# A pairwise-bilinear recommender tower: slots and batched products on two 64x128 tiles, sums on four 128x32 tiles

## The chip, the cores and the metric

The kernel runs on one core of one Trainium2 chip. The metric is the device time of one launch in microseconds. The kernel before was timed three times: median 808.88 us, lowest 808.47, highest 809.74. The profile is of another execution, with tracing on.

## What is computed

Cut to what matters:

```python
e = stack([tbl_f[ids[:, f]] for f in range(32)], axis=1)   # 2048 x 32 x 64
rows, cols = triu_indices(32, k=1)                         # 496 pairs
p, q = e[:, rows, :], e[:, cols, :]
pij = einsum('bpe,dpe,bpd->bp', p, kernel, q)              # kernel: 64 x 496 x 64
z = pij @ W.T + b                                          # 496 -> 256
h = relu(concat([z, dense_ctx], 1) @ W_top1 + b_top1)      # 272 -> 512
h = relu(h @ W_top2 + b_top2)                              # 512 -> 256
y = h @ W_top3                                             # 256 -> 1
```

All of it is fp32. The kernel multiplies W into W_top1 first (the "fold"), so that the 496 pair values and the 16 dense values go through one combined matrix straight to the 512 outputs of the first layer.

## The kernel before, in words

The batch of 2048 is worked in four chunks of 512 rows. The 32 fields are 16 "doubles" of two fields, 128 partitions each. A **slot** (L765) is one pair of doubles (m, j), which holds four pairs of fields: eight matmuls of 64x32 weights, one for each row half and column quarter of the array, stream 512 columns of double m into two PSUM banks (L775). VectorE multiplies the two banks by double j into two blocks of `prod` (L656, `multiply`). Four of a chunk's 92 slots are "within" slots, which pair the fields inside their doubles and are multiplied by four smaller instructions (L653). Two slots make a **quad** of four blocks. A quad is reduced over partitions by `sum_quad` (L806): eight matmuls, again of 64x32 tiles, of a selector `row_sel` (one column of ones in zeros) against `prod`, which add one row for each pair of fields into two PSUM banks of `sums` (L818). There are 46 quads in a chunk, 32 to a group; SUM_LAG units after its last slot a quad is summed.

128 of the pairs are **batched** (L781): the embeddings are the weights and the kernel's slice is streamed (L789, eight 64x32 tiles, 32 batches in a chunk); VectorE multiplies (L667), and ScalarE adds up 64 elements at a time, 16 instructions for a batch (L586, `reduce`). At the end of a chunk `join` (L795) turns these sums with 32 matmuls of 128x32 tiles into the same two banks (L801), and ScalarE copies the banks out (L556, `group_out`). SyncE then writes the dense features into the spare rows of `sums_sb`.

The **layers** of a chunk are run during the next chunk, two outputs at a time, after the slots in LAYERS (L861, whole-array 128x128 matmuls, 4 terms for each output of the first layer). Those of the last chunk stand at the end: `begin` runs the first terms of four outputs while the last copies are under way. Turns (L747) are transposes by TensorE; most doubles of chunks 1 to 3 are transposed by VectorE instead ("squares", L677). The first three doubles of chunk 0 are looked up by one-hot matmuls of 128x32 tiles (L702). POOL gathers the rows by indirect DMA (L501), paced by the count of slots done.

The order on every engine comes from one list, `program()` (L221): slots and batches in a planned order, with the sums, join, reduces, layers and turns put in by lags and places. TensorE, VectorE and ScalarE each walk that list in order. Slots, batches, turns and the layers' banks share a ring of three pairs of PSUM banks (RING, `ring_free`): TensorE may be three units ahead of VectorE. `prod` holds three quads, so VectorE waits for the sum three quads back.

A matmul of fp32 is two MATMUL records in the trace, each with its own weight load. A slot, a batch or a quad's sum is 16 records before.

Of the kernel before, what the change touches and what calls it, by code (L numbers as in the profile page):

```python
# [8 lines left out]
EMB = 64  # L9
# [6 lines left out]
P = 128  # L16
# [57 lines left out]
GROUP_QUADS = 32  # L74
HALVES = 2
QUARTER = 32
NGROUPS = -(-NQUADS // GROUP_QUADS)

RING = 3
SUM_LAG = 4  # L80
# [6 lines left out]
REDUCE_HOLD = 1  # L87

# [10 lines left out]
LAYERS = (10, 21, 25, 38)  # L99


FIRST_BATCH_FROM, FIRST_BATCH_EVERY = 12, 2.5
# [22 lines left out]
BEGUN_TERMS = HALVES  # L125
# [44 lines left out]
def batched_row(m, c):  # L170

    half, n = divmod(((m - BATCHED_ROWS_OF[0]) * 2 + c) * BATCHED_FIELDS, 4 * BATCHED_ROWS)
    return half, n // BATCHED_ROWS * 32 + BATCHED_AT + n % BATCHED_ROWS


def sum_rows():
    rows = [0] * (NSUMS * P)
    for n in range(NBLOCKS):
        quad = n // 4
        for half, pair in enumerate(block_pairs(n)):  # L180
            rows[(quad // GROUP_QUADS * HALVES + half) * P + n % 4 * 32 + quad % GROUP_QUADS] = pair_index(*pair)
    for m in BATCHED_ROWS_OF:
        for c in range(2):
            half, row = batched_row(m, c)
            for r in range(BATCHED_FIELDS):
                rows[(NSUMS - HALVES + half) * P + row + r] = pair_index(2 * BATCH_DOUBLES[0] + r, 2 * m + c)
    return rows
# [28 lines left out]

def last_slot_of_quad(quad):
# [3 lines left out]
def program():  # L221
# [4 lines left out]
    for at, (kind, i, which) in enumerate(ALL_UNITS):  # L226
# [62 lines left out]
def build(nc, moved, tables, ids, looked_ids, dense_t, k_slots, w_cols, l0_b, w_top1, b_top1, w_top2, b_top2, w_top3, out):  # L289
# [6 lines left out]
    with ExitStack() as ctx:  # L296
# [15 lines left out]
        batch_sums = sb("batch_sums", [P, 4, HALVES, P])  # L312
        ids_sb = sb("ids_sb", [P, BATCH // P, NUM_FIELDS], i32)
        ident = sb("ident", [P, P])
        row_sel = sb("row_sel", [P, 63])
# [29 lines left out]
        sums = psum("sums", [P, HALVES, COLS])  # L345
# [74 lines left out]
        def _(sp):  # L420
# [34 lines left out]
            for i in range(NCHUNKS):  # L455
# [55 lines left out]
        def _(act):  # L511
# [16 lines left out]
            for b in range(8):  # L528
                row = 32 * (b % 4) + SPARE_AT
                weights.append((w_comb_sb[row:row + SPARE, NSUMS - HALVES + b // 4, :],  # L530
# [45 lines left out]
            def reduce(i, m, t, c):  # L576
# [6 lines left out]
                half, row = batched_row(m, c)  # L583
# [352 lines left out]
```

## Time and profile before

| what | value |
|---|---|
| median of 3 runs | 808.88 us (808.47 to 809.74) |
| profiled execution: span of the core | 1143.7 us |
| profiled execution: own time beside the span | none listed |
| TensorE busy, matmul records | 1035.1 us, 11668 |
| VectorE busy, instructions | 653.4 us, 620 |
| ScalarE busy, instructions | 543.7 us, 4163 |
| POOL busy, instructions | 466.5 us, 494 |
| granted TensorE clock, mean | 0.939 |

The page lists no time of the profiled execution but its span, which is 335 us more than the median of the runs without a profile. A duration of a single instruction can be read from it; a total has to be read stretch by stretch. The views are: busy times by stretch; the timeline (start, length, engine, line, how many records, and in brackets the idle time before them and who ended it); and the waits (who waited for whom, total us, times, the longest). PE is the matmuls, PEld the weight loads. In a shape such as 64*32 the first number is the rows of the tile, the second its columns.

### The profile page before, as it was taken

Reading aid. Unit: us, or ns where it says so; the run is one execution under the profiler, and the core shown is the slowest. Engines: PE = TensorE matmul, PEld = TensorE weight load, DVE = VectorE, ACT = ScalarE, POOL = GpSimd, SP = SyncE. Lnnn points to the kernel's source line nnn. Section 1 sums busy time; section 2 is a strip of 40 time slices with the busy share of each in tenths; the row PEclk is TensorE's granted clock in tenths of the full one; section 3 lists DMA queues with packets and bytes.
Section 4 is the critical chain, followed back from the end, with each engine's and each line's share of the span. In section 5 each row is a group of like instructions: output and inputs, shape, how many; then the busy total and the mean of one; then the engine's idle time right before and its main releaser. Section 6 shows DMA issues by size and latency. Waiting matters only on the chain.

```text
span 1143.7 us, 29606 instructions
## 1 busy us (share of the span) xinstructions
PE 1035.1 (91%) x11668; PEld 365.4 (32%) x11668; DVE 653.4 (57%) x620; ACT 543.7 (48%) x4163; POOL 466.5 (41%) x494
## 2 busy tenths in 40 slices
PE   6896899959899899999899979999889999999998
PEld 2321332203333333333323323333333333333333
DVE  4361663605555545565555554556556596789990
ACT  0000554505555314665556501366555662599992
POOL 6527225265555554455554555445555400000000
PEclk9896898859998899999999999999999899999999
DMA  7701001022122132022121015101521003100000
GB/s 207 289 10 27 10 13 20 11 60 40 20 39 58 38 76 55 18 47 49 40 58 37 20 22 110 20 17 34 107 46 23 18 3 75 22 3 3 3 3 2
DMA packets 115263, 50.04 MB, mean 44 GB/s; under 512 B 85362, under 2 KB 104562, under 8 KB 114612
## 3 DMA queue, kind: packets, MB, share of 16 engines
q1 hardware_dynamic: 97048, 28.99, 10.6%
q0 software_dynamic: 15616, 16.02, 7.1%
q10 hardware_dynamic: 2460, 3.15, 0.9%
q8 instruction: 91, 1.49, 0.6%
q14 instruction: 48, 0.39, 0.1%
HBM read 38.67 MB, written 9.45 MB: 42 GB/s over the span
## 4 chain that ended last, share of the span: by engine, by line
PE 81%; issue 10%; DVE 6%; another core or an unknown queue 1%; DMA 0%; ACT 0%; DVEq 0%
PE bilinear L775 39%; PE sums L818 15%; PE bilinear L789 14%; PE bilinear L861 8%; DVE prod L656 3%; PE bilinear L702 3%; DVE prod L653 1%; DVE batch_prod L667 1%; PE sums L801 1%; PE bilinear L747 1%; PE bilinear L717 1%; DMA batch_prod<-table 0%; PE sums L717 0%; PE bilinear L712 0%
## 5 line engine op out<-in xcount | busy, mean ns | idle before, releaser
L775 PE MATMUL bilinear<-emb_t,k_sb 64*32 64x512 f32 x5888 | 594.0, 617 | 44.3 <-issue 30.2
L586 ACT ACTIVATE batch_prod<-batch_prod 128x64 f32<-128x64 f32 x2048 | 490.4, 242 | 283.9 <-DVE batch_prod L667 231.8
L656 DVE TENSOR_TENSOR prod<-bilinear,emb_t 128x1024 f32<-128x1024 f32 x352 | 418.8, 1216 | 265.9 <-remote 158.8
L501 POOL DMA_INDIRECT emb<-table,ids_sb x360 | 340.1, 945 | 346.1 <-PE bilinear L775 129.3
L586 ACT ACTIVATION_READ_ACCUMULATOR batch_prod<-batch_prod 128x1 f32 x2048 | 384.7, 188 | 5.4 <-issue 5.1
L818 PE MATMUL sums<-prod,row_sel 64*32 64x512 f32 x2944 | 294.3, 614 | 7.2 <-issue 4.4
L775 PEld LDWEIGHTS bilinear<-emb_t,k_sb 64*32 64x32 f32 x5888 | 161.8, 108 | 370.0 <-issue 306.0
L789 PE MATMUL bilinear<-k_sb,emb_t 64*32 64x512 f32 x2048 | 236.0, 606 | 31.9 <-issue 28.6
L667 DVE TENSOR_TENSOR batch_prod<-bilinear,emb_first 128x1024 f32<-128x1024 f32 x128 | 155.7, 1216 | 140.4 <-remote 126.2
L501 POOL DMA_INDIRECT emb_first<-table,ids_sb x128 | 125.8, 983 | 96.3 <-PE bilinear L775 42.4
L818 PEld LDWEIGHTS sums<-prod,row_sel 64*32 64x32 f32 x2944 | 91.8, 110 | 120.6 <-issue 101.3
L789 PEld LDWEIGHTS bilinear<-k_sb,emb_t 64*32 64x32 f32 x2048 | 57.9, 107 | 156.3 <-issue 123.6
L545 ACT ACTIVATE emb_t<-bilinear 128x512 f32<-128x512 f32 (+1 forms) x22 | 15.7, 713 | 97.9 <-PE bilinear L747 45.8
L861 PE MATMUL bilinear<-sums_sb,w_comb_sb 128*128 128x512 f32 x128 | 56.8, 598 | 0.0
L653 DVE TENSOR_TENSOR prod<-bilinear,emb_t 64x512 f32<-64x512 f32 x64 | 44.1, 689 | 20.8 <-remote 18.8
L567 ACT ACTIVATE h_sb<-bilinear,b_comb_sb 128x512 f32<-128x512 f32 x16 | 11.0, 688 | 86.4 <-PE bilinear L861 55.9
L702 PE MATMUL bilinear<-prod,batch_prod 125*32 125x512 f32 x192 | 32.5, 642 | 11.5 <-issue 11.1
L556 ACT ACTIVATE sums_sb<-sums 128x512 f32<-128x512 f32 x16 | 8.7, 594 | 64.6 <-PE sums L801 45.5
L861 PEld LDWEIGHTS bilinear<-sums_sb,w_comb_sb 128*128 128x128 f32 x128 | 23.7, 190 | 32.5 <-issue 30.6
L861 PE MATMUL bilinear<-h_sb,w_sb 128*128 128x512 f32 x64 | 28.4, 597 | 0.0
L677 DVE STREAM_TRANSPOSE emb_t<-emb 128x512 f32<-128x512 f32 x36 | 25.2, 701 | 0.2
L702 PEld LDWEIGHTS bilinear<-prod,batch_prod 125*32 125x32 f32 x192 | 9.5, 115 | 34.0 <-issue 30.4
(34 smaller groups left out, 125.3 us busy)
## 6 DMA issues: line engine op xcount, KB each, us to landing
moved<-emb SPq DMA_DIRECT2D x36, 256.0 KB
emb<-moved SPq DMA_DIRECT2D x144, 64.0 KB
emb<-table,ids_sb POOLq DMA_INDIRECT x360
emb_first<-table,ids_sb POOLq DMA_INDIRECT x128
k_sb<-k_slots SPq DMA_DIRECT2D x2, 896.0 KB
k_sb<-k_slots SPq DMA_DIRECT2D x1, 1600.0 KB
batch_prod<-table ACTq DMA_DIRECT2D x6, 250.0 KB
k_sb<-k_slots SPq DMA_DIRECT2D x1, 1408.0 KB
```

What stands on the lines that cost most here:

```text
L501: nc.gpsimd.indirect_dma_start(fields_of(i, j, t)[:, f % 2, :], None, tables[f], bass.IndirectOffsetOnAxis(ap=ids_sb[:, start + t, f:f + 1 ...
L545: nc.scalar.activation(emb_t[:, j:j + several, 0:n], bilinear[:, bank:bank + several, 0:n], ACT.Copy).then_inc(s_emb_t, 1)
L586: last = nc.scalar.activation(products, products, ACT.Copy, accum_out=batch_sums[:, t, half, row + f:row + f + 1])
L653: last = nc.vector.tensor_tensor(prod[rows, at + half, 0:n], bilinear[rows, bank + half, 0:n], emb_t[by, double, 0:n], ALU.mult)
L656: last = nc.vector.tensor_tensor(prod[:, at:at + 2, 0:n], bilinear[:, bank:bank + 2, 0:n], emb_t[:, j:j + 1, 0:n].to_broadcast([P, 2, n]), ...
L667: nc.vector.tensor_tensor(batch_prod[:, use % BATCH_PRODS, :, :], bilinear[:, bank:bank + 2, :], first.to_broadcast([P, 2, COLS]), ALU.mul ...
L677: nc.vector.transpose(emb_t[:, j, :], emb[:, at, :, :, :].rearrange("p t f e -> p (t f e)")).then_inc(s_squares, 1)
L702: last = nc.tensor.matmul(bilinear[col:col + QUARTER, bank, :], tables_sb[0:TABLE_PARTS, f, k, e:e + QUARTER], one_hot[0:TABLE_PARTS, n % ...
L775: last = nc.tensor.matmul(bilinear[col:col + QUARTER, bank + row // EMB, 0:n], k_sb[row:row + EMB, operand, col:col + QUARTER], emb_t[row: ...
L789: last = nc.tensor.matmul(bilinear[col:col + QUARTER, bank + row // EMB, :], emb_t[row:row + EMB, m, t * P + col:t * P + col + QUARTER], k ...
L818: last = nc.tensor.matmul(sums[32 * b:32 * b + 32, half, 0:n], row_sel[rows, 31 - pos:63 - pos], prod[rows, at + b, 0:n], start=pos == 0, ...
L861: last = nc.tensor.matmul(layer_bank(i, k)[0:weights.shape[1], 0:n], weights, x, start=term == 0, stop=term == LAYER_TERMS[k] - 1)
```

## The change

It puts each slot (except the within slots) and each batch on two tiles of 64 rows and 128 columns: two matmuls, 4 records, in place of eight matmuls, 16 records. A quad's sum becomes four matmuls of 128x32 tiles, 8 records, into one bank: `row_sel` now has two columns (ones in the upper half, ones in the lower half), so that a block gives two rows. A group is 16 quads in one bank; there are three such groups and a fourth for the batched pairs alone. Two quads are summed at each visit, three units after the second's last slot. The join becomes four whole-array transposes into the batched pairs' own bank, directly behind the last slot; the last two quads follow it. The copies out are one bank each, four in a chunk as before. The dense rows take four DMAs in place of eight, `begin` runs three terms in place of two, and LAYERS and the first chunk's batch pace are moved. ScalarE no longer waits for the constants, `batch_sums` is half as large and not cleared. The terms of a layer's output stay four.

```diff
@@ -71,13 +71,21 @@
 NBLOCKS = len(BLOCKS)
 NQUADS = NBLOCKS // 4
 assert NBLOCKS % 4 == 0 and 2 * NBLOCKS + BATCHED == 496
-GROUP_QUADS = 32
+GROUP_QUADS = 16
 HALVES = 2
 QUARTER = 32
-NGROUPS = -(-NQUADS // GROUP_QUADS)
+VISIT_QUADS = 2
+assert GROUP_QUADS % VISIT_QUADS == 0 and NQUADS % VISIT_QUADS == 0
+NSUMS = 4
+GROUP_OF = [0, 1, 3]
+BATCH_GROUP = 2
+DENSE_GROUP = 3
+assert len(GROUP_OF) == -(-NQUADS // GROUP_QUADS)
 RING = 3
-SUM_LAG = 4
+SUM_LAG = 3
 PROD_BLOCKS = 12
 PROD_QUADS = PROD_BLOCKS // 4
 BATCH_PRODS = 3
@@ -86,6 +94,8 @@
 REDUCE_HOLD = 1
+JOIN_AT = NSLOTS - 1
 TURNS_EARLY = {86: 3, 90: 5}
...
@@ -96,10 +106,10 @@
 MOVED_EARLY = 11
-LAYERS = (10, 21, 25, 38)
-FIRST_BATCH_FROM, FIRST_BATCH_EVERY = 12, 2.5
+LAYERS = (9, 17, 22, 29)
+FIRST_BATCH_FROM, FIRST_BATCH_EVERY = 12, 2.4
 BATCH_FROM, BATCH_EVERY = 12, 2.3
@@ -110,19 +120,16 @@
-BATCHED_AT = NQUADS - (NGROUPS - 1) * GROUP_QUADS
-BATCHED_ROWS = BATCHED // (HALVES * 4)
-SPARE_AT = BATCHED_AT + BATCHED_ROWS
+SPARE_AT = HALVES * (NQUADS % GROUP_QUADS)
 SPARE = 32 - SPARE_AT
-assert HALVES * 4 * SPARE == DENSE and BATCHED_ROWS % BATCHED_FIELDS == 0
-NSUMS = NGROUPS * HALVES
+assert 4 * SPARE == DENSE and BATCHED == P
 LAYER_TERMS = [NSUMS] * 4 + [4] * 2 + [2]
 NOUTS = len(LAYER_TERMS)
 H1_OUTS, H2_OUTS = 4, 6
-BEGUN_TERMS = HALVES
+BEGUN_TERMS = 3
...
@@ -231,9 +241,13 @@
         steps.append((kind, i, which))
         if kind == "slot":
             quads = [q for q in range(NQUADS) if last_slot_of_quad(q) == which]
-            sums += [(at + SUM_LAG, ("sum", i, q)) for q in quads]
-            if which == NSLOTS - 1:
-                sums.append((at + SUM_LAG + 1, ("join", i, 0)))
+            for q in quads:
+                if (q + 1) % VISIT_QUADS == 0:
+                    sums += [(at + SUM_LAG, ("sum", i, n)) for n in range(q + 1 - VISIT_QUADS, q + 1)]
+            if which == JOIN_AT:
+                steps += [r for _, r in reduces if r[1] == i]
+                reduces = [r for r in reduces if r[1][1] != i]
+                steps.append(("join", i, 0))
             if i > 0 and which in SQUARES:
                 steps.append(("squares", i, SQUARES[which]))
             if i + 1 < NCHUNKS and which in SQUARES_EARLY:
@@ -246,13 +260,8 @@
         else:
             reduces += [(at + REDUCE_LAG * (half + 1), ("reduce", i, (*which, half))) for half in range(HALVES)]
         while sums and sums[0][0] <= at:
-            step = sums.pop(0)[1]
-            if step[0] == "join":
-                steps += [r for _, r in reduces if r[1] == step[1]]
-                reduces = [r for r in reduces if r[1][1] != step[1]]
-            steps.append(step)
-        copy_near = any(due <= at + REDUCE_HOLD and kind == "sum" and (n + 1) % GROUP_QUADS == 0
-                        for due, (kind, _, n) in sums)
+            steps.append(sums.pop(0)[1])
...
@@ -395,6 +404,9 @@
                 return bilinear[:, k % (2 * RING), :]
             return bilinear[:, ring_bank("layer", i, k - k % 2) + k % 2, :]
+        def sums_bank(group):
+            return sums[:, group % 2, :]
...
@@ -459,9 +471,9 @@
                             move(i + 1, j)
                 at = CHUNKS[i][0] * P
                 sp.wait_ge(s_sums_out, (i + 1) * NSUMS)
-                for b in range(8):
-                    row = 32 * (b % 4) + SPARE_AT
-                    sp.dma_start(sums_sb[row:row + SPARE, NSUMS - HALVES + b // 4, 0:cols(i)],
+                for b in range(4):
+                    row = 32 * b + SPARE_AT
+                    sp.dma_start(sums_sb[row:row + SPARE, DENSE_GROUP, 0:cols(i)],
                                  dense_t[b * SPARE:(b + 1) * SPARE, at:at + cols(i)]).then_inc(s_dense, 16)
...
@@ -545,16 +557,15 @@
                 nc.scalar.activation(emb_t[:, j:j + several, 0:n], bilinear[:, bank:bank + several, 0:n],
                                      ACT.Copy).then_inc(s_emb_t, 1)
-            def group_out(i, g):
-                if g < NGROUPS - 1:
-                    act.wait_ge(s_summed, i * NQUADS + GROUP_QUADS * (g + 1))
+            def group_out(i, group):
+                if group == BATCH_GROUP:
+                    act.wait_ge(s_joined, i + 1)
                 else:
-                    act.wait_ge(s_joined, i + 1)
+                    act.wait_ge(s_summed, i * NQUADS + min(GROUP_QUADS * (GROUP_OF.index(group) + 1), NQUADS))
                 wait(act, s_layer, i * NOUTS)
-                for half in range(HALVES):
-                    nc.scalar.activation(sums_sb[:, g * HALVES + half, 0:cols(i)], sums[:, half, 0:cols(i)],
-                                         ACT.Copy).then_inc(s_sums_out, 1)
+                nc.scalar.activation(sums_sb[:, group, 0:cols(i)], sums_bank(group)[:, 0:cols(i)],
+                                     ACT.Copy).then_inc(s_sums_out, 1)
             def layer_out(i, k):
                 n = cols(i)
...
@@ -769,9 +779,17 @@
                 operand = OPERANDS.index((m, j))
                 row_ready(("slot", i, s))
                 ring_free("slot", i, s)
+                if j is not None:
+                    for row in (0, EMB):
+                        last = nc.tensor.matmul(bilinear[:, bank + row // EMB, 0:n], k_sb[row:row + EMB, operand, :],
+                                                emb_t[row:row + EMB, m, 0:n], start=True, stop=True,
+                                                tile_position=(row, 0))
+                    last.then_inc(s_bilinear, 1)
+                    return
                 for row in (0, EMB):
                     for col in range(0, P, QUARTER):
-                        double = m if j is not None else within_doubles(m, row // EMB)[col // EMB]
+                        double = within_doubles(m, row // EMB)[col // EMB]
                         last = nc.tensor.matmul(bilinear[col:col + QUARTER, bank + row // EMB, 0:n],
                                                 k_sb[row:row + EMB, operand, col:col + QUARTER],
                                                 emb_t[row:row + EMB, double, 0:n], start=True, stop=True,
@@ -785,22 +803,17 @@
                 row_ready(("batch", i, (m, t)))
                 ring_free("batch", i, (m, t))
                 for row in (0, EMB):
-                    for col in range(0, P, QUARTER):
-                        last = nc.tensor.matmul(bilinear[col:col + QUARTER, bank + row // EMB, :],
-                                                emb_t[row:row + EMB, m, t * P + col:t * P + col + QUARTER],
-                                                k_sb[row:row + EMB, operand:operand + len(BATCH_DOUBLES), :],
-                                                start=True, stop=True, tile_position=(row, col))
+                    last = nc.tensor.matmul(bilinear[:, bank + row // EMB, :], emb_t[row:row + EMB, m, t * P:(t + 1) * P],
+                                            k_sb[row:row + EMB, operand:operand + len(BATCH_DOUBLES), :],
+                                            start=True, stop=True, tile_position=(row, 0))
                 last.then_inc(s_batch, 1)
             def join(i):
                 pe.wait_ge(s_reduced, 2 * BATCHES_TO[i + 1])
-                for half in range(HALVES):
-                    for t in range(CHUNKS[i][1]):
-                        for col in range(0, P, QUARTER):
-                            last = nc.tensor.matmul(sums[col:col + QUARTER, half, t * P:(t + 1) * P],
-                                                    batch_sums[:, t, half, col:col + QUARTER], ident[:],
-                                                    start=False, stop=t == CHUNKS[i][1] - 1, tile_position=(0, col))
+                pe.wait_ge(s_sums_out, i * NSUMS + BATCH_GROUP - 1)
+                for t in range(CHUNKS[i][1]):
+                    last = nc.tensor.transpose(sums_bank(BATCH_GROUP)[:, t * P:(t + 1) * P], batch_sums[:, t, :], ident[:])
                 last.then_inc(s_joined, 1)
             def sum_quad(i, quad):
@@ -808,17 +821,15 @@
                 group, pos = divmod(quad, GROUP_QUADS)
                 if pos == 0:
-                    wait(pe, s_sums_out, i * NSUMS + group * HALVES)
+                    wait(pe, s_sums_out, i * NSUMS + GROUP_OF[group] - 1)
                     pe.wait_ge(s_folded_out, 1 + NSUMS)
                 pe.wait_ge(s_prod, i * NSLOTS + last_slot_of_quad(quad) + 1)
                 at = (i * NBLOCKS + 4 * quad) % PROD_BLOCKS
-                for half in range(HALVES):
-                    rows = slice(half * EMB, (half + 1) * EMB)
-                    for b in range(4):
-                        last = nc.tensor.matmul(sums[32 * b:32 * b + 32, half, 0:n], row_sel[rows, 31 - pos:63 - pos],
-                                                prod[rows, at + b, 0:n], start=pos == 0,
-                                                stop=pos == GROUP_QUADS - 1,
-                                                tile_position=(half * EMB, 32 * b))
+                first = (GROUP_QUADS - 1 - pos) * HALVES
+                for b in range(4):
+                    last = nc.tensor.matmul(sums_bank(GROUP_OF[group])[32 * b:32 * b + 32, 0:n], row_sel[:, first:first + 32],
+                                            prod[:, at + b, 0:n], start=pos == 0,
+                                            stop=pos == GROUP_QUADS - 1 or quad == NQUADS - 1, tile_position=(0, 32 * b))
                 last.then_inc(s_summed, 1)
...
@@ -849,8 +860,8 @@
                 for term in terms:
                     if k < H1_OUTS:
                         pe.wait_ge(s_sums_out, i * NSUMS + term + 1)
-                        if term == NSUMS - HALVES:
-                            pe.wait_ge(s_dense, (i + 1) * (16 * 8))
+                        if term == DENSE_GROUP:
...
```

## Rows read from the trace of the kernel before

**Rows 1.** The page's head and its engine lines: busy time, share of the span, instructions

```profile
span 1143.7 us, 29606 instructions
PE 1035.1 (91%) x11668; PEld 365.4 (32%) x11668; DVE 653.4 (57%) x620; ACT 543.7 (48%) x4163; POOL 466.5 (41%) x494
```

**Rows 2.** Busy time by stretch: start, four chunks, tail, and a steady piece

```profile
core 0: us, PE busy (x) PEld busy (x) DVE busy (x) ACT busy (x) POOL busy (x), PEclk, DMA share, GB/s
0.00:60.30 60.30, 45.41 (x228) 16.52 (x228) 25.08 (x39) 3.08 (x4) 35.71 (x38) 0.92 0.70 235
60.30:390.10 329.80, 284.75 (x2870) 92.12 (x2870) 160.04 (x145) 135.68 (x1041) 159.75 (x170) 0.84 0.15 29
390.10:677.10 287.00, 264.51 (x2853) 95.20 (x2852) 158.99 (x149) 135.20 (x1037) 151.08 (x160) 0.98 0.21 42
677.10:945.50 268.40, 246.77 (x2853) 90.48 (x2852) 159.48 (x149) 134.34 (x1037) 119.98 (x127) 0.97 0.20 41
945.50:1117.00 171.50, 169.14 (x2767) 60.15 (x2760) 149.85 (x142) 129.61 (x1035) 0.00 (x0) 1.00 0.09 18
1117.00:1143.70 26.70, 24.54 (x123) 10.88 (x116) 0.00 (x0) 5.80 (x9) 0.00 (x0) 1.00 0.01 2
1063.60:1106.10 42.50, 42.46 (x792) 15.34 (x792) 42.27 (x38) 40.61 (x334) 0.00 (x0) 1.00 0.01 3
```

**Rows 3.** Waits of the whole span: who waited for what, us, times, longest

```profile
PEld bilinear L775 <- issue: 306.0, 593, 2.8
PEld bilinear L789 <- issue: 123.6, 213, 5.0
PEld sums L818 <- issue: 101.3, 289, 2.0
POOL emb L501 <- PE bilinear L747: 89.8, 7, 20.2
```

**Rows 4.** Timeline of TensorE and VectorE in the last chunk

```profile
1052.59 1.07 PE L818 MATMUL sums<-prod,row_sel 64*32 64x512 f32 x16
1053.45 1.07 PE L789 MATMUL bilinear<-k_sb,emb_t 64*32 64x512 f32 x16
1054.31 1.93 PE L775 MATMUL bilinear<-emb_t,k_sb 64*32 64x512 f32 x32
1106.04 5.78 DVE L656 TENSOR_TENSOR prod<-bilinear,emb_t 128x1024 f32<-128x1024 f32 x5
```

**Rows 5.** Timeline around the first two outputs of a layer: matmuls, then weight loads

```profile
954.73 1.07 PE L775 MATMUL bilinear<-emb_t,k_sb 64*32 64x512 f32 x16
955.73 7.13 PE L861 MATMUL bilinear<-sums_sb,w_comb_sb 128*128 128x512 f32 x16
962.79 1.09 PE L775 MATMUL bilinear<-emb_t,k_sb 64*32 64x512 f32 x16
...
955.73 0.30 PEld L861 LDWEIGHTS bilinear<-sums_sb,w_comb_sb 128*128 128x128 f32 x2 [0.84 <-issue]
956.26 0.19 PEld L861 LDWEIGHTS bilinear<-sums_sb,w_comb_sb 128*128 128x128 f32 x1 [0.24 <-issue]
956.69 0.19 PEld L861 LDWEIGHTS bilinear<-sums_sb,w_comb_sb 128*128 128x128 f32 x1 [0.24 <-issue]
...
962.79 0.18 PEld L775 LDWEIGHTS bilinear<-emb_t,k_sb 64*32 64x32 f32 x16 [0.76 <-issue]
963.25 0.15 PEld L818 LDWEIGHTS sums<-prod,row_sel 64*32 64x32 f32 x8 [0.28 <-issue]
```

**Rows 6.** Timeline of TensorE at the last join

```profile
1115.96 1.09 PE L818 MATMUL sums<-prod,row_sel 64*32 64x512 f32 x16 [1.79 <-DVE prod L656]
1116.98 1.95 PE L801 MATMUL sums<-ident,batch_sums 128*32 128x128 f32 x64
1118.87 0.70 PE L861 MATMUL bilinear<-sums_sb,w_comb_sb 128*128 128x512 f32 x1
```

**Rows 7.** What the sums of L818 waited for, in us and times

```profile
  ACT sums_sb L556: 4.5, 8
```

More of the change, by code:

```diff
@@ L170, in batched_row @@
 def batched_row(m, c):
-    half, n = divmod(((m - BATCHED_ROWS_OF[0]) * 2 + c) * BATCHED_FIELDS, 4 * BATCHED_ROWS)
-    return half, n // BATCHED_ROWS * 32 + BATCHED_AT + n % BATCHED_ROWS
+    return ((m - BATCHED_ROWS_OF[0]) * 2 + c) * BATCHED_FIELDS
 def sum_rows():
@@ L178, in sum_rows @@
     for n in range(NBLOCKS):
-        quad = n // 4
+        group, pos = divmod(n // 4, GROUP_QUADS)
         for half, pair in enumerate(block_pairs(n)):
-            rows[(quad // GROUP_QUADS * HALVES + half) * P + n % 4 * 32 + quad % GROUP_QUADS] = pair_index(*pair)
+            rows[GROUP_OF[group] * P + n % 4 * 32 + HALVES * pos + half] = pair_index(*pair)
     for m in BATCHED_ROWS_OF:
         for c in range(2):
-            half, row = batched_row(m, c)
             for r in range(BATCHED_FIELDS):
-                rows[(NSUMS - HALVES + half) * P + row + r] = pair_index(2 * BATCH_DOUBLES[0] + r, 2 * m + c)
+                rows[BATCH_GROUP * P + batched_row(m, c) + r] = pair_index(2 * BATCH_DOUBLES[0] + r, 2 * m + c)
     return rows
@@ L214, with ends_group @@
 FIRST_OF_ROW = [{m: next(u for u in order if row_of(u) == m) for m in range(1, DOUBLES)} for order in UNITS]
+def ends_group(quad):
+    return (quad + 1) % GROUP_QUADS == 0 or quad == NQUADS - 1
 def last_slot_of_quad(quad):
@@ L248, in program @@
         while sums and sums[0][0] <= at:
-            step = sums.pop(0)[1]
-            if step[0] == "join":
-                steps += [r for _, r in reduces if r[1] == step[1]]
-                reduces = [r for r in reduces if r[1][1] != step[1]]
-            steps.append(step)
-        copy_near = any(due <= at + REDUCE_HOLD and kind == "sum" and (n + 1) % GROUP_QUADS == 0
-                        for due, (kind, _, n) in sums)
+            steps.append(sums.pop(0)[1])
+        copy_near = any(due <= at + REDUCE_HOLD and ends_group(n) for due, (_, _, n) in sums)
         while reduces and reduces[0][0] <= at and not copy_near:
@@ L311, in build @@
         batch_prod = sb("batch_prod", [P, BATCH_PRODS, 2, COLS])
-        batch_sums = sb("batch_sums", [P, 4, HALVES, P])
+        batch_sums = sb("batch_sums", [P, 4, P])
         ids_sb = sb("ids_sb", [P, BATCH // P, NUM_FIELDS], i32)
         ident = sb("ident", [P, P])
-        row_sel = sb("row_sel", [P, 63])
+        row_sel = sb("row_sel", [P, 62])
         rows_i32 = sb("rows_i32", [P, TABLE_STEPS], i32)
@@ L344, in build @@
         bilinear = psum("bilinear", [P, 2 * RING, COLS])
-        sums = psum("sums", [P, HALVES, COLS])
+        sums = psum("sums", [P, 2, COLS])
         s_ids = [sem(f"s_ids{n}") for n in range(2)]
@@ L527, in _ @@
             ]
-            for b in range(8):
-                row = 32 * (b % 4) + SPARE_AT
-                weights.append((w_comb_sb[row:row + SPARE, NSUMS - HALVES + b // 4, :],
+            for b in range(4):
+                row = 32 * b + SPARE_AT
+                weights.append((w_comb_sb[row:row + SPARE, DENSE_GROUP, :],
                                 w_top1[D1 + b * SPARE:D1 + (b + 1) * SPARE, :]))
@@ L582, in reduce @@
                     wait(act, s_joined, i)
-                half, row = batched_row(m, c)
+                row = batched_row(m, c)
                 for f in range(BATCHED_FIELDS):
@@ L586, in reduce @@
                     last = nc.scalar.activation(products, products, ACT.Copy,
-                                                accum_out=batch_sums[:, t, half, row + f:row + f + 1])
+                                                accum_out=batch_sums[:, t, row + f:row + f + 1])
                 last.then_inc(s_reduced, 1)
-            act.wait_ge(s_consts, 4)
             for kind, i, which in PROGRAM:
@@ L593, in _ @@
                     turn_out(i, *which)
-                elif kind == "sum" and (which + 1) % GROUP_QUADS == 0:
-                    group_out(i, which // GROUP_QUADS)
+                elif kind == "sum" and ends_group(which):
+                    group_out(i, GROUP_OF[which // GROUP_QUADS])
                 elif kind == "join":
-                    group_out(i, NGROUPS - 1)
+                    group_out(i, BATCH_GROUP)
                 elif kind == "reduce":
@@ L607, in _ @@
             dve.wait_ge(s_consts, 2)
-            nc.vector.memset(row_sel[:, 31:32], 1.0).then_inc(s_consts, 1)
-            nc.vector.memset(batch_sums[:], 0.0).then_inc(s_consts, 1)
+            nc.vector.memset(row_sel[0:EMB, 30:31], 1.0).then_inc(s_consts, 1)
+            nc.vector.memset(row_sel[EMB:P, 31:32], 1.0).then_inc(s_consts, 1)
             dve.wait_ge(s_rows, 1)
@@ L630, in _ @@
                 dve.wait_ge(s_folded, at + 2)
-                if g >= NSUMS - HALVES:
+                if g == DENSE_GROUP:
                     parts_out = [slice(32 * b, 32 * b + SPARE_AT) for b in range(4)]
@@ L814, in sum_quad @@
                 at = (i * NBLOCKS + 4 * quad) % PROD_BLOCKS
-                for half in range(HALVES):
-                    rows = slice(half * EMB, (half + 1) * EMB)
-                    for b in range(4):
-                        last = nc.tensor.matmul(sums[32 * b:32 * b + 32, half, 0:n], row_sel[rows, 31 - pos:63 - pos],
-                                                prod[rows, at + b, 0:n], start=pos == 0,
-                                                stop=pos == GROUP_QUADS - 1,
-                                                tile_position=(half * EMB, 32 * b))
+                first = (GROUP_QUADS - 1 - pos) * HALVES
+                for b in range(4):
+                    last = nc.tensor.matmul(sums_bank(GROUP_OF[group])[32 * b:32 * b + 32, 0:n], row_sel[:, first:first + 32],
+                                            prod[:, at + b, 0:n], start=pos == 0,
+                                            stop=pos == GROUP_QUADS - 1 or quad == NQUADS - 1, tile_position=(0, 32 * b))
                 last.then_inc(s_summed, 1)
@@ L833, in layer @@
                 if i == 0 and k == 0:
-                    pe.wait_ge(s_weights, 16 * 11)
+                    pe.wait_ge(s_weights, 16 * 7)
                 if i < NCHUNKS - 1:
```

1 line of the change is left out of this document (added).

## The prediction

> **What bounds the kernel now.** I read the page's engine lines first: TensorE is busy for 91% of the span [rows 1]. But the span is 335 us above the median without a profile, so I next cut it into stretches [rows 2]. Chunk 3, for which nothing is gathered any more, takes 171.5 us with TensorE busy for 169.14. Chunks 1 and 2, with nearly the same records, take 287.0 and 268.4 us. The waits say why: 531 us of the weight loads' idle time in three lines is "issue", time in which nothing that the profile shows was awaited [rows 3]. Chunk 3 is therefore my model of the run without a profile, and the long issue gaps in the others I take for something that tracing mostly brings.
>
> Chunk 3 can be rebuilt. A slot, a batch and a quad's sum each take 0.86 us (1052.59 to 1053.45, and 1.72 for two slots) [rows 4]. 92 slots, 32 batches and 46 sums are 170 units, 146.0 us. The layers are 26 full matmuls of two records at 0.43 us [rows 5], 22.4 us. The join takes 1.9 us [rows 6]. With 1.5 us for changes of shape (below) that is 171.8, against 171.5 seen: TensorE leaves almost nothing idle. VectorE starts an operation every 1.14 us (five in 5.78, the last 1.21 long) [rows 4]. In the piece from 1063.6 to 1106.1 TensorE is busy for 42.46 of 42.50 us, VectorE for 42.27 and ScalarE for 40.61 [rows 2]. So TensorE is the bound and the two others stand right behind it.
>
> The whole without a profile: 60.3 us of start, 172 less 22.4 of layers plus 9.5 for chunk 0 (13 turns, each four records of 0.11 and two changes of shape), twice 174 (two early turns more), 171.5 and a tail of 26.7 make 766; chunk 0 has a gather wait (7 waits of POOL on turns, the longest 20.2 [rows 3]) and a clock of 0.84 [rows 2], which I put at 17. That gives 783; 26 us of the median stay unexplained. They matter below.
>
> **The change, part by part.** Streaming first. A slot on two 64x128 tiles is four records of 512 columns, two for each row half. If the halves run side by side, as the two row halves do today (16 records in 0.86 us), the slot takes 0.86 us again. The sum with four 128x32 tiles is eight records over four column quarters: 0.86 again. The join shows that quarters run side by side: 64 records of 128 columns in 1.89 us, some 0.11 for each four [rows 6]. Layer terms stay at four, the fold at four groups. So 64% of TensorE's records go (11,668 to 4,180 by my count) and no streaming time does. What can gain is only issue time.
>
> What is added is a change of the array's shape. Today slots, batches and sums all have the shape 64x32, and it changes 71 times in all, at layers, turns and joins. From the planner's new order I count 265 changes: 120 into 64x128, 92 into 128x32, 16 into 64x32 (within slots), 37 into the whole array.
>
> Two rows price one change. From L775 to the layer, the next start comes 1.00 us after the last unit's instead of 0.86 [rows 5]: 0.14, of which some 0.05 is that eight tiles start one after the other (16 records of 0.59 in 1.07 us, two rounds at 0.43). On the way back I expect the next start at 955.73 + 0.53 + 15 x 0.43 = 962.71 and see 962.79: 0.08. So 0.09 us is the emptying. Then the first weight load is no longer hidden: after it comes 0.53 instead of 0.43 with 128 columns (955.73 to 956.26, then 956.69), and 0.46 with 32 (962.79 to 963.25). That is 0.10 and 0.03.
>
> Into 64x128: 0.09 + 0.10, plus 0.02 of staggered tiles, 0.21. Into 128x32: 0.13. Into the whole: 0.21. Into 64x32: 0.13. Sum: 120 x 0.21 + 92 x 0.13 + 37 x 0.21 + 16 x 0.13 = 47.0 us. Today's 71 by the same prices, with 0.24 into the whole for its eight staggered tiles: 34 x 0.12 + 33 x 0.24 + 4 x 0.17 = 12.7. **Added: 34.3 us.** No row shows a 64x128 tile. The load of 64 rows could cost as little as the 32-column one (0.03, the sum then 9 us less), or the two tiles' loads could follow each other (0.10 more each, 12 us more). I take the whole array's price, since the column count is the same and since the joins' 128 rows by 32 columns cost no more than 64 by 32.
>
> The page "TensorEngine Tiling (Array Packing)" of the Trainium skill, section Key Properties, says that changing the tiling mode, not just the tile, drains the TensorE. The two starts in [rows 5] agree, and it is the rule that speaks against this change: every visit to the sums now pays two changes.
>
> Removed: the join's 16 rounds of 0.11 become four, 1.3 us a chunk, 5.2 us. The sums waited 4.5 us for ScalarE's two-bank copies [rows 7]; with a second bank and a copy of one bank this goes, except that quad 32 uses the bank of quad 31. A visit comes 5 to 6 units later, 4 us, against a copy of 0.6: hidden. I take 4.0 us. TensorE's idle time in chunk 3 was 2.4 us (171.50 less 169.14); the slower TensorE lets VectorE catch up, and I credit 1.5 a chunk, 6 us.
>
> Moved: two sums in a row give VectorE no new unit for 1.72 + 0.34 = 2.06 us. It has 1.14 us an operation; per visit of 4 slots and 1.74 batches it needs 5.74 x 1.14 = 6.5 us, TensorE 7.74 x 0.86 + 0.34 = 7.0. The ring of three lets 1.5 to 2 operations wait, about what the visit takes. Bounds: nothing, or one half operation a visit (0.57 x 92 = 52 us). I take 0.05 a visit, 4.6 us, because mean times leave VectorE 0.5 us. `prod` needs the sum three quads back, which the visit just gave. The join waits for all reduces: the last batch lies seven slots, four sums and a turn ahead, some 11 us, against 4 us of reduces and a backlog of under 4: nothing. Behind it on TensorE stand the last two quads, whose products VectorE makes meanwhile. The copy of the last group, four DMA issues of SyncE and the landing lie under `begin`, now 12 matmuls or 10.3 us (8 and 6.9 before, and the tail's TensorE was not idle). The layers' first pair at slot 9 comes 7 us after the last quads. POOL's gathers and SyncE's moves are paced by slots and go slower with them. Constants and weight DMAs at the start lie under the table loads: nothing.
>
> Sum: 34.3 - 5.2 - 4.0 - 6.0 + 4.6 = **+23.7 us**. Against the span of 1143.7 the sum can't be used, since that span also loses most of its issue gaps; I add it to the median: 808.9 + 23.7 = 832.6.
>
> **The rivals.** *Issue is a bound without a profile too.* If the unexplained 26 us, and the 17 that I put to chunk 0, are issue gaps of the kind in [rows 3], they shrink with the records: 64% of 43 is 27 us, and to be faster the visits must cost less than the sum says. With the cheap weight load (9 less) that gives 797; without it 805. For it: the gaps are many and stand at weight loads. Against: in chunk 3 records come every 54 ns with none. Chance 0.20 (0.17 faster).
>
> The page "TensorE: Matmul & The Clock Gate", section "Wait — 56ns, not 53.3ns?", says that without hardware decoding the sequencer spends about 62 ns on each MATMUL. By that rule a unit would need 0.99 us. The trace disagrees: 0.86.
>
> *Changes are partly hidden*, since TensorE often waits a little for the ring at the same places: half of the 34 us, 815 us. Chance 0.10. The busy 169.14 of 171.5 speaks against.
>
> *VectorE starves behind each pair of sums* and the ring can't make it up: 0.25 us a visit more, 23 us, 856. It decides as soon as TensorE, returning from a visit, finds fewer than two products queued. Chance 0.12.
>
> *The two 64x128 tiles don't overlap:* 480 units cost 0.86 more each, 413 us, 1246. Only 64x32 tiles are seen to overlap by rows. Chance 0.02.
>
> *The shape doesn't matter to the trace-free run*, gains and costs meet: within 0.2%. Chance 0.02.
>
> **How the numbers follow.** The forecast case has 0.54, and its own range is 820 to 845 (the weight load's two bounds). The issue rival reaches to 797, starving to 856. Leaving out half of the first and most of the second, the range is 802 to 852. 0.2%, 1.6 us, is about what a measurement can tell from no change here. Faster: 0.17 of the issue rival and 0.02 of others, 0.19; same 0.04; slower 0.77.
>
> **What the profile after would show.** Right: chunk 3 takes 177 to 178 us; from a sum to the next slot's start 0.09 more than within a shape, and the slot's first round 0.53; 16-record units are 4 and 8 records in 0.86 us; the span falls far more than the median, since chunks 1 and 2 lose their issue gaps. Wrong: a chunk 3 of 172 us or less (changes cost nothing or are hidden); a slot of 1.7 us (no overlap); idle time before L818 or the slot behind it that ends with VectorE (starving); or a chunk 3 as forecast with a median below 809 (the issue rival).

## The result and the profile after

The changed kernel takes 862.81 us (861.93 to 864.45), the one before 808.67 in the same comparison: a ratio of 1.067 (95% interval 1.0655 to 1.0686), **54.1 us slower**. The forecast was 23.7 us slower, at most 43. The direction held, the size did not.

The page's head and engine lines of the changed kernel, which answer to [rows 1]:

```profile
span 860.8 us, 14652 instructions
...
PE 799.6 (93%) x4196; PEld 266.7 (31%) x4196; DVE 644.6 (75%) x617; ACT 538.7 (63%) x4163; POOL 466.6 (54%) x494
```

This span is near the time without a profile, while that of before was 335 us above it. Busy time by start, four chunks (from join to join) and tail, as in [rows 2]:

```profile
0.00:42.70 42.70, 32.23 (x224) 10.80 (x224) 22.51 (x36) 3.08 (x4) 29.78 (x33) 1.00 0.83 272
42.70:228.30 185.60, 173.41 (x966) 58.94 (x965) 153.01 (x140) 134.52 (x1041) 132.75 (x141) 0.99 0.21 47
228.30:447.60 219.30, 193.10 (x984) 63.75 (x984) 154.91 (x147) 132.38 (x1037) 165.94 (x176) 0.94 0.33 66
447.60:641.50 193.90, 188.91 (x987) 62.50 (x985) 156.95 (x149) 132.38 (x1037) 138.13 (x147) 1.00 0.29 59
641.50:832.50 191.00, 186.61 (x970) 60.78 (x969) 154.91 (x146) 130.46 (x1035) 0.00 (x0) 1.00 0.07 15
832.50:860.80 28.30, 25.32 (x74) 9.95 (x72) 2.31 (x3) 5.91 (x9) 0.00 (x0) 1.00 0.00 1
```

Two things stand out. Chunk 3 takes 191.0 us where 177 to 178 was forecast. And chunk 1 is 25 us longer than chunk 2. TensorE's timeline at that place, then SyncE's queue:

```profile
244.11 2.81 PE L872 MATMUL bilinear<-sums_sb,w_comb_sb 128*128 128x512 f32 x6
268.58 2.04 PE L872 MATMUL bilinear<-sums_sb,w_comb_sb 128*128 128x512 f32 x2 [21.66 <-DMA sums_sb<-dense_t]
```

```profile
251.52 0.38 SPq L457 DMA_DIRECT2D moved<-emb  x1
253.87 1.90 SPq L462 DMA_DIRECT2D emb<-moved  x4
261.54 0.38 SPq L457 DMA_DIRECT2D moved<-emb  x1
263.87 1.90 SPq L462 DMA_DIRECT2D emb<-moved  x4
265.81 1.41 SPq L476 DMA_DIRECT2D sums_sb<-dense_t  x4
```

The four small writes of the dense rows stand in SyncE's queue behind the moves of doubles 8 to 10, which wait for gathers that come one double in 10 us; the first layer of chunk 0 waits 21.66 us for them. Nothing in that order is new. The wait costs more than its own length: while TensorE idled, its granted clock fell to 0.50 (1.2 GHz), where it stood from 249.7 to 273.4, and the matmul records behind the wait start 0.85 us apart instead of 0.43 until 273, some 2.5 us more. The join ahead of it waited 1.96 us for ScalarE, and behind it the clock stood at 0.50 too, from 229.3 to 232.5. With 21.66 and 2.5 that accounts for most of the 25 us.

Now the steady part. A timeline of TensorE around one visit to the sums, with the weight loads below it:

```profile
704.76 1.13 PE L785 MATMUL bilinear<-emb_t,k_sb 64*128 64x512 f32 x4
705.82 1.92 PE L830 MATMUL sums<-prod,row_sel 128*32 128x512 f32 x16
707.67 1.13 PE L785 MATMUL bilinear<-emb_t,k_sb 64*128 64x512 f32 x4
708.63 1.02 PE L806 MATMUL bilinear<-k_sb,emb_t 64*128 64x512 f32 x4
709.49 1.02 PE L785 MATMUL bilinear<-emb_t,k_sb 64*128 64x512 f32 x4
```

```profile
707.67 0.30 PEld L785 LDWEIGHTS bilinear<-emb_t,k_sb 64*128 64x128 f32 x4 [0.84 <-issue]
708.20 0.19 PEld L806 LDWEIGHTS bilinear<-k_sb,emb_t 64*128 64x128 f32 x2 [0.24 <-issue]
708.63 0.19 PEld L806 LDWEIGHTS bilinear<-k_sb,emb_t 64*128 64x128 f32 x2 [0.23 <-issue]
```

A slot's four records start in two rounds 0.43 us apart, and behind the unit at 708.63 the next starts at 709.49, 0.86 later, so the two 64x128 tiles do run side by side. Two sums should take 1.72 us and take 1.85 (705.82 to 707.67); the slot behind them takes 0.96 (707.67 to 708.63), its first load exposed (707.67 to 708.20 is 0.53, then 0.43). Those are the priced changes. The rest is waits for VectorE, which itself runs dry behind the visit:

```profile
708.92 1.22 DVE L666 TENSOR_TENSOR prod<-bilinear,emb_t 128x1024 f32<-128x1024 f32 x1 [0.20 <-PE bilinear L785]
```

What TensorE's loads waited for in chunk 3, in us, times and longest, in the changed kernel:

```profile
PEld bilinear L785 <- DVE prod L666: 23.3, 36, 1.4
```

and in the kernel before with one constant changed (e4 below):

```profile
PEld bilinear L775 <- DVE prod L656: 15.4, 38, 0.9
```

For a cleaner split I took every round of TensorE in chunk 3, and for each the time from the round ahead less 0.4295 us, the distance inside a shape. A unit in another shape than the one ahead is a "change"; one in the same shape that starts over 0.02 us late is "late". Excess in us, gap plus exposed first load:

```
kernel                    changes            late            join to join, chunks 1, 2, 3
e4 (order of before)     10: 1.2 + 0.5     8: 3.9 + 0.2     178.7 178.4 171.5
changed kernel           60: 7.3 + 3.9    30: 8.0 + 3.1     219.4 193.8 191.0
e3 (changed, moved 8)    60: 7.7 + 4.1    30: 8.4 + 3.5     193.3 193.8 192.5
e1 (pairs, old shapes)   10: 1.5 + 0.5    39: 12.6 + 0.8    219.4 188.2 181.9
e2 (eight tiles)         55: 7.9 + 1.5    35: 11.8 + 0.7    218.9 194.4 190.7
e8 (one quad a visit)   105: 11.2 + 6.8    2: 1.2 + 0.2     190.6 190.7 188.1
e7 (changed, half DVE)   60: 6.9 + 3.9     3: 2.5 + 0.3     185.7 186.4 182.4
```

Changed against e4: 9.5 us more of changes and 7.0 us more of late units in a chunk. Where the join stands at the end of a chunk, chunk 3 is shorter in the kernels with the old join, because five of its slots ran ahead of the join before, 4.3 us (four in e1, with its lag of 3). Of e3's chunk 3, 1.5 us over that of the changed kernel come in a stretch at a granted clock of 0.51 (711.5 to 715.0).

### The profile page after: what moved, and what is told of

The parts are those of the page before. It is cut to its first block, busy times and chain, and to the rows that moved or that the text cites. A ratio compares the mean times of both kernels' runs of the same rounds, so it can differ in the third digit from the quotient of the medians.

```text
span 860.8 us, 14652 instructions
## 1 busy us (share of the span) xinstructions
PE 799.6 (93%) x4196; PEld 266.7 (31%) x4196; DVE 644.6 (75%) x617; ACT 538.7 (63%) x4163; POOL 466.6 (54%) x494
## 4 chain that ended last, share of the span: by engine, by line
PE 79%; DVE 8%; issue 5%; POOL 4%; DMA 2%; ACT 1%; SPq 0%; DVEq 0%; POOLq 0%
PE bilinear L785 32%; PE sums L830 18%; PE bilinear L806 13%; PE bilinear L872 11%; POOL emb L513 3%; DVE prod L666 3%; PE bilinear L712 3%; DVE prod L663 2%; DVE batch_prod L677 2%; PE bilinear L793 1%; DMA sums_sb<-looked_ids 1%; POOL emb_first L513 1%; PE bilinear L757 1%; ACT batch_prod L597 1%; DVE emb_t L687 1%
## 5 line engine op out<-in xcount | busy, mean ns | idle before, releaser
L785 PE MATMUL bilinear<-emb_t,k_sb 64*128 64x512 f32 x1408 | 360.9, 617 | 19.4 <-DVE prod L663 6.9
L785 PEld LDWEIGHTS bilinear<-emb_t,k_sb 64*128 64x128 f32 x1408 | 121.1, 186 | 238.0 <-issue 126.8
L830 PE MATMUL sums<-prod,row_sel 128*32 128x512 f32 x1472 | 177.2, 598 | 0.8 <-DVE prod L666 0.8
L806 PE MATMUL bilinear<-k_sb,emb_t 64*128 64x512 f32 x512 | 139.4, 621 | 4.7 <-DVE batch_prod L677 3.2
L872 PE MATMUL bilinear<-sums_sb,w_comb_sb 128*128 128x512 f32 x128 | 59.5, 619 | 21.7 <-DMA sums_sb<-dense_t 21.7
L830 PEld LDWEIGHTS sums<-prod,row_sel 128*32 128x32 f32 x1472 | 38.3, 109 | 124.5 <-issue 112.8
L806 PEld LDWEIGHTS bilinear<-k_sb,emb_t 64*128 64x128 f32 x512 | 43.6, 186 | 85.6 <-issue 43.4
L712 PE MATMUL bilinear<-prod,batch_prod 125*32 125x512 f32 x192 | 23.5, 623 | 10.5 <-DVE prod L632 10.5
L582 ACT ACTIVATE sums_sb<-bilinear,b_sb 128x512 f32<-128x512 f32 x8 | 5.5, 687 | 25.7 <-PE bilinear L872 25.7
```

What stands on the lines that cost most here:

```text
L712: last = nc.tensor.matmul(bilinear[col:col + QUARTER, bank, :], tables_sb[0:TABLE_PARTS, f, k, e:e + QUARTER], one_hot[0:TABLE_PARTS, n % ...
L785: last = nc.tensor.matmul(bilinear[:, bank + row // EMB, 0:n], k_sb[row:row + EMB, operand, :], emb_t[row:row + EMB, m, 0:n], start=True, ...
L806: last = nc.tensor.matmul(bilinear[:, bank + row // EMB, :], emb_t[row:row + EMB, m, t * P:(t + 1) * P], k_sb[row:row + EMB, operand:opera ...
L830: last = nc.tensor.matmul(sums_bank(GROUP_OF[group])[32 * b:32 * b + 32, 0:n], row_sel[:, first:first + 32], prod[:, at + b, 0:n], start=p ...
L872: last = nc.tensor.matmul(layer_bank(i, k)[0:weights.shape[1], 0:n], weights, x, start=term == 0, stop=term == LAYER_TERMS[k] - 1)
```

## The experiments

Ratios are to the kernel before, on the same chip, with 95% intervals.

**Order alone (e1).** The sums' order of the change in the old shapes; the join keeps its place behind some of the next chunk's slots:

```diff
-SUM_LAG = 4
+SUM_LAG = 3
+VISIT_QUADS = 2
...
-            sums += [(at + SUM_LAG, ("sum", i, q)) for q in quads]
+            for q in quads:
+                if (q + 1) % VISIT_QUADS == 0:
+                    sums += [(at + SUM_LAG, ("sum", i, n)) for n in range(q + 1 - VISIT_QUADS, q + 1)]
```

> The kernel before with its shapes unchanged and only the order of the sums taken from the change (two quads a visit, lag 3). Theory (about half of the late units come from two sums in a row, whatever the shape): without changes of shape VectorE's product is late behind a visit as in the changed kernel, but the exposed load is 0.02 instead of 0.10; 4 to 6 us a chunk, 825 to 833. Rival (late units are only a consequence of the shape changes): within 3 us of the kernel before, 806 to 812.

842.38 us, 1.042 (1.038 to 1.046): 34.7 us slower without one new change of shape, more even than the theory said. The rival falls. TensorE and then VectorE around one visit of e1:

```profile
721.28 1.09 PE L778 MATMUL bilinear<-emb_t,k_sb 64*32 64x512 f32 x16
722.16 1.93 PE L821 MATMUL sums<-prod,row_sel 64*32 64x512 f32 x32
723.88 1.07 PE L778 MATMUL bilinear<-emb_t,k_sb 64*32 64x512 f32 x16
724.74 1.07 PE L792 MATMUL bilinear<-k_sb,emb_t 64*32 64x512 f32 x16
725.60 3.03 PE L778 MATMUL bilinear<-emb_t,k_sb 64*32 64x512 f32 x48
728.67 1.09 PE L792 MATMUL bilinear<-k_sb,emb_t 64*32 64x512 f32 x16
```

```profile
722.27 1.22 DVE L670 TENSOR_TENSOR batch_prod<-bilinear,emb_first 128x1024 f32<-128x1024 f32 x1
723.41 1.22 DVE L659 TENSOR_TENSOR prod<-bilinear,emb_t 128x1024 f32<-128x1024 f32 x1
725.12 1.22 DVE L659 TENSOR_TENSOR prod<-bilinear,emb_t 128x1024 f32<-128x1024 f32 x1 [0.50 <-PE bilinear L778]
726.27 1.21 DVE L670 TENSOR_TENSOR batch_prod<-bilinear,emb_first 128x1024 f32<-128x1024 f32 x1
```

When the visit starts at 722.16, VectorE has two products still to make. They last until 724.62, 2.46 us. The next can start at 725.12, after the visit, a whole slot and its latency: 2.96 us. VectorE idles 0.50. It then works without a gap, TensorE catches up with the ring and waits: five units from 723.88 should take 4.29 us and take 4.79 to 728.67.

**Eight tiles again (e2).** The changed kernel with the loop over four column quarters put back into slot and batch, so that both are eight 64x32 tiles again:

```diff
-                    last = nc.tensor.matmul(bilinear[:, bank + row // EMB, :], emb_t[row:row + EMB, m, t * P:(t + 1) * P],
+                    for col in range(0, P, QUARTER):
+                        last = nc.tensor.matmul(bilinear[col:col + QUARTER, bank + row // EMB, :],
...
```

> The changed kernel with slots and batches back on eight 64x32 tiles; sums stay on 128x32, the same number of changes. Theory (a first weight load of 128 columns is exposed for 0.10 us after each of 27 changes and 30 late units a chunk, one of 32 columns for 0.02): 57 x 0.08 x 4 = 18 us less, and 0.04 more of staggered tiles at 27 changes a chunk, 4 us: 849. Rival (each change has one price, whatever the tile): 863, within 3.

864.68 us, 1.070 (1.067 to 1.073), no gain: my theory missed as a time, and the number is the rival's. The table shows that the loads did get cheaper (7.0 to 2.2 us a chunk for changes and late units) and that the late units' gaps took it back (8.0 to 11.8): where VectorE paces, TensorE's savings turn into waits.

**SyncE's order (e3, e4).** One constant, in the changed kernel and in the one before:

```diff
-MOVED_EARLY = 11
+MOVED_EARLY = 8
```

> The changed kernel with doubles 8 and 10 moved by SyncE behind the write of the dense rows instead of ahead of it (MOVED_EARLY 8). Theory (the one wait of 21.7 us for dense_t in chunk 1 is only the order of SyncE's queue behind the gathers of doubles 8 to 10): 863 less 15 to 22, 841 to 848. Rival (the gathers themselves bound the start of chunk 1, and the wait moves to the next squares): 858 to 863.

> The same one constant in the kernel before. Theory (the 26 us that the rebuilt sum left open are this same wait, which the traced execution hid under its issue gaps): 808.7 less 20 to 30, 779 to 789. Rival (the 26 us are issue gaps that also exist without a profile): 805 to 809.

e3: 836.92 us, 1.035 (1.033 to 1.038), 26 us less, 4 below the range expected. My range had only the wait in it, not the half clock behind it: e3's mean granted clock is 0.998, that of the changed kernel 0.982. e4: **781.56 us, 0.967 (0.964 to 0.969)**, 26 us less. Both theories hold, and e1's trace has the wait in the old shapes too, 27.2 us. So the 26 us between the two orders are this wait and the clock behind it. The trace of e4, with the same 29,606 instructions as before, has a span of only 779.7 us, and its chunks from join to join show what the kernel before does without issue gaps:

```profile
224.30:403.00 178.70, 176.71 (x2860) 62.99 (x2852) 156.48 (x149) 131.49 (x1037) 134.95 (x143) 1.00 0.33 66
403.00:581.50 178.50, 176.86 (x2862) 63.08 (x2854) 156.24 (x149) 131.53 (x1037) 134.95 (x143) 1.00 0.32 64
581.50:752.90 171.40, 169.03 (x2763) 60.23 (x2756) 149.97 (x142) 129.59 (x1035) 29.25 (x31) 1.00 0.16 33
```

**VectorE lightened (e5 to e7).** In e4's kernel, in the paired order and in the changed kernel, all with MOVED_EARLY 8. VectorE multiplies only the first half of the columns of each slot; the other half of these products is left out, so the outputs are not those of the reference, and only the times are used:

```diff
-                    last = nc.vector.tensor_tensor(prod[:, at:at + 2, 0:n], bilinear[:, bank:bank + 2, 0:n],
+                    half = n // 2
+                    last = nc.vector.tensor_tensor(prod[:, at:at + 2, 0:half], bilinear[:, bank:bank + 2, 0:half],
...
```

> The kernel before with MOVED_EARLY 8 and with VectorE multiplying only the first half of the columns of each slot's two blocks (the second half of these products is left out and old contents are summed). TensorE's work is the same. Both theories: the late units of chunk 3 (4.1 us a chunk) go, 781.6 less 10 to 16: 766 to 772. It is the floor for the next two.

> Two quads a visit and lag 3 in the shapes of the kernel before, MOVED_EARLY 8, the same half of the slots' products left out. Theory (pairing costs only because VectorE runs dry behind a visit and then holds the ring): the 35 us of the paired order go, within 4 us of the halved kernel before, 766 to 774. Rival (two sums in a row cost TensorE itself, or ScalarE's reduces hold it): 780 or more.

> The changed kernel with MOVED_EARLY 8 and the same half of the slots' products left out. Theory (a change of shape has its own price on TensorE, 34.3 us in all less 5.2 of the join by the prediction's sum): 29 us above the halved kernel before, 793 to 801. Rival (the changes cost less than priced and waits for VectorE make up all of the loss): within 10 us of the halved kernel before, under 780.

771.58, 778.55 and 803.50 us. Pairing now costs 7 us instead of 35: most of its price was VectorE, as the theory said, but 778.55 is 3 us above what it allowed. Chunks 1 and 2 are 3.4 us longer each than e5's, and some 2 us of that stand in two waits near a chunk's end. At the first early turn a slot waits 1.07 us for ScalarE's copy of the turn, 0.15 in e5. And at the within slots VectorE waits for a paired sum to free `prod`, and TensorE then for VectorE, where the same wait of TensorE is 0.21 in e5:

```profile
571.51 2.80 DVE L656 TENSOR_TENSOR prod<-bilinear,emb_t 64x512 f32<-64x512 f32 x4 [2.14 <-PE sums L822]
574.45 2.81 PE L779 MATMUL bilinear<-emb_t,k_sb 64*32 64x512 f32 x48 [1.33 <-DVE prod L656]
```

The rest of the 7 us stays open. The changed kernel is 31.9 us above e5, against 29 expected (803.50 is 2.5 above the range), and 25.0 above e6; its late units in chunk 3 fell from 30 to 3. With the join's 5.2 given back, the changes of shape cost 25.0 + 5.2 = 30 us by my estimate. (Part of it may be the layers' places, which e6 doesn't have, and the 5.2 was not tried alone.) In its chunk 3 TensorE is busy for 179.90 of 182.40 us, VectorE for 111.59:

```profile
591.70:774.10 182.40, 179.90 (x971) 63.24 (x969) 111.59 (x146) 129.69 (x1035) 24.54 (x26) 1.00 0.14 29
```

**One quad a visit (e8).** VISIT_QUADS 1 in e3's kernel.

> The changed kernel with MOVED_EARLY 8 and one quad a visit (VISIT_QUADS 1): 92 more visits. Theory (both prices add up): 92 x 0.34 = 31 us more of shape changes, 20 to 30 us less of starving: 836.9 plus 0 to 12, 837 to 849. Rival (changes hide under waits for VectorE): less than 825, since the waits that pairing brings are gone. Rival (pairing costs nothing once the shapes change): 862 to 870.

825.35 us, 1.020 (1.019 to 1.022): 11.6 us faster than with pairs, in spite of 45 more changes in chunk 3. My theory's range missed by 12 us. Against e3 the changes became 6.2 us a chunk dearer, 25 in four chunks, while late units fell by 10.5 a chunk, 42 in all; I had allowed 20 to 30. (The difference of the two, 17, is more than the 11.6 measured, since chunk 3 stands here for all: join to join, e8 gains 4.4 us there, but 2.7 and 3.1 in chunks 1 and 2.) So in the new shapes pairing costs about 11.6 + 25 = 37 us of waits, near the 35 of the old shapes, and saves 25 of changes. Here the changes don't hide under waits: while TensorE changes shape VectorE works on, and only 2 units of chunk 3 are late.

**The smaller edits (e9, e10).** In e4's kernel SUM_LAG 3, and LAYERS (9, 17, 22, 29).

> The kernel before with MOVED_EARLY 8 and SUM_LAG 3, one quad a visit: the part of the paired order that is not pairing. Theory (pairing alone makes VectorE run dry): within 3 us of 781.6. Rival (the shorter lag makes the sums wait for VectorE's products): 795 or more.

> The kernel before with MOVED_EARLY 8 and the layers at slots 9, 17, 22 and 29. Theory (the layers' places matter little): 779 to 784. Rival (layers close together starve VectorE and hold back the ring): 788 or more.

783.18 (+1.6) and 788.28 us (+6.7). The lag is not what made e1 slow, which leaves 33 us to the pairing. For the layers my theory missed and the rival's time came: their closer places do cost. Whether by starving VectorE, as the rival has it, was not tried alone.

**Eight tiles with VectorE light (e11).** e7's kernel, which leaves half of the slots' products out, with slots and batches on eight 64x32 tiles.

> The changed kernel with slots and batches on eight 64x32 tiles, MOVED_EARLY 8, and half of the slots' products left out. Theory (the cheaper weight load was real but was eaten by waits for VectorE in the full kernel): by the traced rounds 27 first loads a chunk of 0.02 instead of 0.10, less 0.04 for leaving eight staggered tiles: 4 x 27 x 0.04 = 4 us below the halved changed kernel, 798 to 801. Rival (it is no gain at all): 803 to 805.

798.83 us, 4.7 less than e7. The cheaper load is real once VectorE doesn't pace.

**Turns later (e12).** In chunk 0 of e4 the first early turn waits 5.9 us for a gather. TURNS_EARLY {89: 3, 91: 5} in e4's kernel.

> The kernel before with MOVED_EARLY 8 and the early turns at slots 89 and 91 instead of 86 and 90. TensorE waits 6 us in chunk 0 at the first early turn for a gather. Theory: the slots put ahead of it hide 2 to 5 of that, 777 to 780. Rival (the gathers bound what follows as well, or the turned doubles are then late for chunk after chunk): 781 or more.

**778.85 us, 0.965 (0.963 to 0.967)**, the fastest of all and inside the theory's range; the wait at the first early turn of chunk 0 fell from 5.9 to 3.2 us in the trace.

## Why the prediction was right and wrong, step by step

- *Streaming stays the same.* Right: 0.86 us for a unit in each new shape.
- *The price of the changes, 34.3 us.* Right in mechanism and size: the trace has the 265 changes that I counted, the table has 9.5 us a chunk more, 38 in all, and e7 less e6 with the join gives 30. The rule from "TensorEngine Tiling (Array Packing)" of the Trainium skill, section Key Properties, that a change of mode drains TensorE, agrees with the trace: beyond the 0.43 of a round, the next start comes 0.10 us late into the sums' tiles and 0.11 out of them.
- *The join, 5.2 us less.* In chunk 0 it takes 0.58 us from its first start to the next unit's (228.28 to 228.86), against 1.88 in e4: 1.3 less, as priced. But there it waited 1.96 us for ScalarE's last reduces, to which my sum gave nothing. It was not tried alone.
- *The copies, 4.0 us less.* Too much. The 4.5 us of [rows 7] hold idle time of weight loads, most of which lies under running matmuls. In e4's trace the sums' matmuls come 0.39 us late behind a copy at three places, about 1.2 us in all; in the changed kernel none waits. It was not tried alone.
- *Moved: two sums in a row, +4.6 us.* **This is the step that failed.** I compared the 2.06 us of the visit with 1.5 to 2 products queued. But VectorE's next work comes only after the visit and one whole unit with its latency, 2.96 us in e1, against 2.46 of work in hand. Pairing alone costs 33 us there. It was my starving rival, with its chance of 0.12; its point of decision was right, and its price, 4.6 + 23 = 28 us, was near. The step's other half, that `prod` is free because the visit just gave it, fails near the end of chunks 1 and 2: at the within slots VectorE waits 1.1 us for the paired sum in e1 and 1.2 in the changed kernel, and in e4 never.
- *Idle time that the slower TensorE would take back, -6.0 us.* Wrong in sign. Late units grew from 4.1 to 11.1 us a chunk, 28 us in all. The rebuilt chunk 3 had matched its 171.5 us by luck: five of its slots lie ahead of the earlier join, 4.3 us too many in my sum, and that hid 4.1 us of waits for VectorE. The whole of 783 was partly luck too. It lies near e4's 781.56, but its start of 60.3 us, read from the traced execution, takes 42.2 in e4, while chunks 0 to 2 were put some 15 us too short.
- *The layers' earlier places.* I only asked whether their inputs were ready. In the old shapes they cost 6.7 us (e10); in the changed kernel they were not tried alone.
- *The 26 us left open.* I gave them to rare issue gaps as a rival. They were the wait for the dense rows, behind SyncE's moves, and the half clock after it; the trace of the kernel before shows no such wait, under its own gaps. The issue rival falls: the traces of e4 and e1 have the same number of records and no such gaps.

The balance: 38 of changes and 28 of late units less 5.2 of the join is 61; measured are 54.1. In the rows, chunk 0 gives less than its share: 185.6 us, against e4's 182.1 less the 4.3 of slots ahead of its join, 7.8 and not 15. The 7 us between are in the waits of chunk 0. In e4 TensorE waits there for gathers at two turns, 5.9 and 1.0 us:

```profile
PE bilinear L747 <- DMA emb_first<-table,ids_sb: 5.9, 1, 5.9
PE bilinear L747 <- DMA emb<-table,ids_sb: 1.0, 1, 1.0
```

The changed kernel's trace has no wait of TensorE for a gather in chunk 0: its slower TensorE comes to the turns after the rows are there.

The same page of the Trainium skill, "TensorEngine Tiling (Array Packing)", says in its section PSUM Bottleneck that tiling speeds up TensorE but not the emptying of PSUM. The runs agree: VectorE's one product a unit is such a limit here (e5: 10 us less time with half of it gone).

## What to carry to other kernels

Where three engines are busy within 5% of each other, an order counts as much as a sum: for each stretch in which the producer feeds nothing, add the first unit behind it and its latency, and compare with the work that the ring can hold. In these kernels a change of TensorE's tile shape costs about 0.10 us of emptying and the first load on top, 0.10 with 128 columns or 0.02 with 32; group work by shape only as far as the consumer can go without supply. And look at the in-order DMA queue ahead of any small transfer: one constant there brought 26 us here, more than any other edit.

## What the runs showed of the hardware that was not expected

The trace of the kernel before had a span 335 us above its time; e4's, with the same number of instructions and a time of 781.56 us, one of 779.7, and e1's, with the constants of before for SyncE's order, 840.8 for 842.38. Long gaps of "issue" in one recording need thus be no property of the kernel. Two tiles of 64x128 over different row halves stream side by side like eight of 64x32, and a 64-row load of 128 columns is exposed for the same 0.10 us as one of 128 rows. During the 21.66 us without work TensorE's granted clock fell to 0.50, and it was 1.00 again from 273.6, after some 5 us of matmuls.
